# Graph attention: logits issued a slot ahead on PE, and the heads' operands written by two repeating DMAs per graph

## What was changed

On PE the logits of head `w + 1` are issued at the beginning of slot `w`, ahead of the turn and of the attention product; the logits of head 0 are issued in slot 7 of the iteration before. On DVE both maxima of a head now come with one weighted sum between them, and the leak of the head before comes after them; the split of queries and keys is done one slot earlier. The eleven DMAs per graph that wrote the heads' operands are two: the parts of a pair's graphs lie in adjoining rows (24 rows of queries, 24 of keys per graph), and each DMA repeats 24 rows for all 8 heads. `queriesT` now has a copy per head, with ones only in that head's rows. The set-up of the stage has more selects on GpSimd, and two wide copies on ACT.

```diff
+def query_row(b, k):
+    return (2 * b * PARTS + k) * HEADS
+
+def key_row(b, k):
+    return ((2 * b + 1) * PARTS + k) * HEADS
...
-        queriesT = two("c_queriesT", [P, NODES], BF16)
+        queriesT = two("c_queriesT", [P, HEADS, NODES], BF16)
...
-        HEAD_MOVES = HEADS + PARTS
+        HEAD_MOVES = 2
...
                         sp.wait_ge(keys, count(g, 8, back=2))
-                        own = 2 * HEADS * par(g)
-                        for h in range(HEADS):
-                            sp.dma_start(head_keys[par(g)][h:h + 65:32, h, :], qkT[own + h:own + h + 65:32, :]).then_inc(headed[par(g)], 16)
-                        for k in range(PARTS):
-                            row = 32 * k + HEADS
-                            sp.dma_start(queriesT[par(g)][row:row + HEADS, :], qkT[own + row:own + row + HEADS, :]).then_inc(headed[par(g)], 16)
+                        for to, first in ((queriesT, query_row(par(g), 0)), (head_keys, key_row(par(g), 0))):
+                            own = slice(first, first + PARTS * HEADS)
+                            sp.dma_start(to[par(g)][own, :, :], qkT[own, :].unsqueeze(1).to_broadcast([PARTS * HEADS, HEADS, NODES])).then_inc(headed[par(g)], 16)
...
             @block.vector
...
                         maxima(w, 0)
-                        weigh(g, n)
-                        if g and w:
-                            leak(w - 1)
                         if w == 5 and g0:
                             dve.wait_ge(stats, count(g0, 4, TILES))
                             dve.wait_ge(scale, count(g0, 4, back=2))
+                        weigh(g, n)
+                        maxima(w, 1)
+                        if w == 5 and (h := g0):
+                            for t in range(TILES):
+                                dve.bn_aggr(mv[par(h)][:, t, :], st[par(h)][:, t, :]).then_inc(stats, 1)
                         weigh(g, n + 1)
+                        if g and w:
+                            leak(w - 1)
+                        if n + 2 < end:
+                            weigh(g, n + 2)
...
-                        if w == 4 and (h := g3) and par(h):
+                        if w == 3 and (h := g3) and par(h):
                             dve.wait_ge(split, pairs(h, 5, 4))
...
-                        maxima(w, 1)
-                        if w == 5 and (h := g0):
-                            for t in range(TILES):
-                                dve.bn_aggr(mv[par(h)][:, t, :], st[par(h)][:, t, :]).then_inc(stats, 1)
-                        if n + 2 < end:
-                            weigh(g, n + 2)
...
             @block.scalar
...
-                            if w == 1:
+                            if w == 0:
                                 act.wait_ge(qk, pairs(g, 1))
...
-                            if w == 1 or w == 3:
-                                act.wait_ge(split, pairs(g, 5, w))
+                            if w == 0 or w == 2:
+                                act.wait_ge(split, pairs(g, 5, w + 1))
                                 act.copy(part[:, :], rest[:, :]).then_inc(split, 1)
...
             @block.tensor
...
-                    def logits(h):
-                        if g := g5:
+                    def logits(g, h):
+                        if g:
...
-                                mm = nc.tensor.matmul(p_k[h % 2][:, t * NODES:(t + 1) * NODES], queriesT[par(g)][:, t * P:(t + 1) * P],
+                                mm = nc.tensor.matmul(p_k[h % 2][:, t * NODES:(t + 1) * NODES], queriesT[par(g)][:, h, t * P:(t + 1) * P],
                                                       head_keys[par(g)][:, h, :], start=True, stop=True)
...
                     for w in range(8):
+                        logits(*((g5, w + 1) if w < 7 else (g4, 0)))
                         turn(w)
-                        logits(w)
-                        if w:
-                            attend(w - 1)
-                        if w % 2 == 0:
-                            value_rows(w // 2)
                         if w == 0 and (g := at(3)) and par(g):
...
                             mm.then_inc(qk, 1)
+                        if w:
+                            attend(w - 1)
+                        if w % 2 == 0:
+                            value_rows(w // 2)
...
 def gnn1_weights(...):
+            @block.scalar
+            def _(act):
+                act.wait_ge(picks, PICKS)
+                for b in range(2):
+                    act.copy(queriesT[b][:, :, :], pick_key[b][:, :].unsqueeze(2).to_broadcast([P, HEADS, NODES]))
...
```

More of the change, by code:

```diff
@@ L1 @@
+import itertools
 from contextlib import ExitStack
@@ L713, in body @@
                                     dve.bn_stats(st[par(h)][:, t, :], x[:, t * D:(t + 1) * D]).then_inc(stats, 1)
[L714 to L717, removed]
-                        if w == 4 and (h := g3) and par(h):
+                        if w == 2 and (h := g3) and par(h):
+                            dve.wait_ge(split, pairs(h, 5, 2))
+                            dve.scalar_tensor_tensor(out=rest[:, :], in0=part[:, :], scalar=part1[:, 0:1], in1=rest[:, :],
+                                                     op0=ALU.mult, op1=ALU.add).then_inc(split, 1)
+                        if w == 3 and (h := g3) and par(h):
                             dve.wait_ge(split, pairs(h, 5, 4))
@@ L826, in body @@
                 def body(at):
-                    g5, g6, g7 = at(5), at(6), at(7)
-                    def logits(h):
-                        if g := g5:
+                    g4, g5, g6, g7 = at(4), at(5), at(6), at(7)
+                    def logits(g, h):
+                        if g:
                             if h == 0:
@@ L926, in gnn1_weights @@
         query_ones = sb("w_query_ones", [1, P])
-        pick_key = sb("w_pick_key", [P, HEADS])
-        pick_query = sb("w_pick_query", [P, HEADS])
-        is_key = sb("w_is_key", [P, 1])
+        pick_key = [sb(f"w_pick_key{b}", [P, HEADS]) for b in range(2)]
+        pick_query = [sb(f"w_pick_query{b}", [P, HEADS]) for b in range(2)]
+        in_part = [sb(f"w_in_part{k}", [P, 4]) for k in range(PARTS)]
         p_w = [bank("w_pw0"), bank("w_pw1")]
@@ L933, in gnn1_weights @@
         picks, wide, products, steps = (sem(n) for n in ("w_picks", "w_wide", "w_products", "w_steps"))
+        PICKS = 6 + 4 * PARTS + 4
         with nc.Block() as block:
@@ L937, in _ @@
             def _(pool):
[L938 to L941, removed]
-                for k in range(PARTS):
[L943 to L950, removed]
+                for to in (*pick_key, *pick_query):
+                    pool.memset(to[:, :], 0.0).then_inc(picks, 1)
@@ new lines, in _ @@
+                for k in (1, 2):
+                    pool.memset(in_part[k][:, :], -1.0).then_inc(picks, 1)
+                n = 6
+                for k in range(PARTS):
+                    pool.wait_ge(picks, n)
+                    for b in range(2):
+                        for to, row in ((pick_key[b], key_row(b, k)), (pick_query[b], query_row(b, k))):
+                            pool.affine_select(out=to[:, :], in_=to[:, :], compare_op=ALU.not_equal, fill=1.0, base=-row,
+                                               pattern=[[-1, HEADS]], channel_multiplier=1).then_inc(picks, 1)
+                    n += 4
+                    if k:
+                        pool.affine_select(out=in_part[k][:, :], in_=in_part[k][:, :], compare_op=ALU.is_ge, fill=0.0, base=-k * HEADS,
+                                           pattern=[[-PARTS * HEADS, 4]], channel_multiplier=1).then_inc(picks, 1)
+                        pool.wait_ge(picks, n + 1)
+                        pool.affine_select(out=in_part[k][:, :], in_=in_part[k][:, :], compare_op=ALU.is_ge, fill=0.0, base=PARTS * HEADS - 1,
+                                           pattern=[[PARTS * HEADS, 4]], channel_multiplier=-1).then_inc(picks, 1)
+                        n += 2
@@ L951, in _ @@
+                assert n == PICKS
                 pool.memset(minus[:, :], -1.0)
-                pool.wait_ge(picks, 6 + 2 * PARTS)
+                pool.wait_ge(picks, PICKS)
                 for b in range(2):
                     pool.memset(V[b][:, :, :, D], 1.0)
-                    pool.tensor_copy(head_keys[b][:, :, :], pick_query[:, :].unsqueeze(2).to_broadcast([P, HEADS, NODES]))
+                    pool.tensor_copy(head_keys[b][:, :, :], pick_query[b][:, :].unsqueeze(2).to_broadcast([P, HEADS, NODES]))
@@ L963, in _ @@
                 dve.wait_ge(steps, 6)
-                for k in range(2 * PARTS):
-                    keys, queries = slice(16 * k, 16 * k + HEADS), slice(16 * k + HEADS, 16 * k + 2 * HEADS)
+                for b, k in itertools.product(range(2), range(PARTS)):
+                    keys, queries = (slice(row, row + HEADS) for row in (key_row(b, k), query_row(b, k)))
                     dve.tensor_copy(key_cols[:, keys], fc_b[:, :]).then_inc(wide, 1)
@@ L969, in _ @@
```

(6 more changed lines are left out.)

## The program it belongs to

```python
def _L1_gnn_ref(feats, adj_mat, fc_w, fc_b, q_w, q_b, k_w, k_b, fp_w, fp_b):
    feat_proj = (feats @ fc_w + fc_b).reshape(bs, n, HEADS, dim).transpose(0, 2, 1, 3)
    q = feat_proj @ q_w + q_b
    k = feat_proj @ k_w + k_b
    logits = q + jnp.swapaxes(k, -1, -2)
    masked = logits + (1.0 - adj_mat[:, None]) * NEG
    masked = jax.nn.leaky_relu(masked, negative_slope=0.01)
    attn = jax.nn.softmax(masked, axis=-1)
    out = attn @ feat_proj
    out = out.transpose(0, 2, 1, 3).reshape(bs, n, HEADS * dim)
    out = out @ fp_w + fp_b + feats
    return jax.nn.sigmoid(out)
...
x = x + _L1_gnn_ref(_layernorm(x, axis=-1), adj, ...)
```

## Where the time went without the edit

| | |
|---|---|
| time, median of 3 runs | 1666.63 us (1666.51 to 1670.59) |
| the profiled execution's own time | 1667.06 us |
| its span | 1665.4 us |
| PE (matmul) busy | 1374.2 us, 83% |
| PEld (weight load) busy | 1186.3 us, 71% |
| DVE busy | 1120.6 us, 67% |
| ACT busy | 971.5 us, 58% |
| POOL (GpSimd) busy | 560.3 us, 34% |

### Profiler output for the unedited kernel

How to read it: one execution, slowest core, us unless ns; L and a number is a source line. 1 busy time by engine, 2 the same in 40 slices (tenths; PEclk the granted TensorE clock), 3 DMA queues, 4 the chain that set the end, 5 groups by cost and what they waited for, 6 DMA issues and landing times. The chain is left out here.

```text
span 1665.4 us, 40034 instructions
## 1 busy us (share of the span) xinstructions
PE 1374.2 (83%) x9480; PEld 1186.3 (71%) x9481; DVE 1120.6 (67%) x4532; ACT 971.5 (58%) x2389; POOL 560.3 (34%) x877
## 2 busy tenths in 40 slices
PE   2999979998478888888888888878888499999950
PEld 1777779998257766767676777767777489999950
DVE  3999856665478888888888888866655444444425
ACT  1666646664277777777777777744444244444433
POOL 3887621111211111111111100017767545555540
PEclk9999989999589999999999999979998899999985
DMA  7322110000100000000000000033111322222239
GB/s 215 101 89 88 63 30 1 0 0 1 43 15 15 15 15 16 14 15 14 15 14 15 14 15 15 2 127 70 44 41 40 67 64 70 71 70 71 70 85 252
DMA packets 94616, 82.57 MB, mean 50 GB/s; under 512 B 11062, under 2 KB 79030, under 8 KB 94390
## 3 DMA queue, kind: packets, MB, share of 16 engines
q1 hardware_dynamic: 75302, 57.71, 12.4%
q0 software_dynamic: 8704, 17.91, 3.4%
q10 hardware_dynamic: 10512, 5.90, 1.4%
HBM read 56.50 MB, written 24.20 MB: 48 GB/s over the span
## 5 line engine op out<-in xcount | busy, mean ns | idle before, releaser
L880 PE MATMUL c_po<-c_V,c_ET 128*128 128x129 f32 x2048 | 279.9, 280 | 86.0 <-DVE c_z L685 83.6
L880 PEld LDWEIGHTS c_po<-c_V,c_ET 128*128 128x128 f32 x2048 | 249.4, 191 | 109.2 <-DVE c_z L685 67.7
L787 ACT ACTIVATE c_E<-c_L,c_shift 128x256 f32<-128x256 f32 x512 | 234.1, 511 | 1.4 <-DVE c_shift L740 1.4
L774 ACT COPY c_ET<-c_pe 128x512 f32<-128x512 f32 x256 | 149.3, 584 | 145.0 <-PE c_pe L103 143.7
L1514 ACT ACTIVATE e_hT<-e_ph,e_b 128x256 f32<-128x256 f32 x288 | 120.8, 471 | 170.1 <-PE e_ph L1544 168.6
L652 DVE CUSTOM_DVE_ANT_0 c_L<-c_pk,c_mask 128x256 f32<-128x256 f32 x512 | 208.5, 410 | 13.7 <-PE c_pk L838 13.7
L659 DVE SCALAR_TENSOR_TENSOR c_L<-c_L 128x512 f32<-128x512 f32 x256 | 175.3, 685 | 7.7 <-PE c_pk L838 3.3
L749 POOL TENSOR_TENSOR c_ve<-c_mv,lneps 128x2 f32<-128x2 f32 x32 | 16.3, 510 | 475.7 <-DVE c_mv L731 475.7
L1496 POOL DMA_INDIRECT rows_out<-e_y,e_to x144 | 140.4, 975 | 57.2 <-issue 57.2
L685 DVE SCALAR_TENSOR_TENSOR c_z<-c_po,c_inv,c_z 128x128 f32<-128x128 f32 x448 | 155.3, 347 | 2.2
L103 PEld LDWEIGHTS c_pe<-ident,c_E 128*128 128x128 f32 x1024 | 123.7, 142 | 45.8 <-issue 41.0
(11 more groups left out here) (220 smaller groups left out, 2626.0 us busy)
## 6 DMA issues: line engine op xcount, KB each, us to landing
e_xg<-rows_in SPq DMA_DIRECT2D x72, 129.0 KB
a_AT<-in_adjT SPq DMA_DIRECT2D x32, 256.0 KB, 2.7
WC<-in_WrT SPq DMA_DIRECT2D x32, 256.0 KB, 2.8
c_AN<-in_adj SPq DMA_DIRECT2D x32, 256.0 KB, 2.7
f_y<-rows_out SPq DMA_DIRECT2D x16, 512.0 KB, 6.1
X<-in_x SPq DMA_DIRECT2D x8, 512.0 KB, 7.3
c_head_keys<-c_qkT SPq DMA_DIRECT2D x256, 1.5 KB
out<-X ACTq DMA_DIRECT2D x8, 512.0 KB, 4.4
```

The costliest lines, as they stand in the source:

```text
L774: act.copy(ET[w % 2][:, :], p_e[w % 2][:, :]).then_inc(e_sb, 1)
L787: act.activation(E[par(g)][:, t, h, :], L[par(g)][:, t, h, :], ACT.Exp, bias=shift[par(g)][:, n:n + 1]).then_inc(exped, 1)
L880: mm = nc.tensor.matmul(p_o[i % 2][:, c:c + D + 1], ET[w % 2][:, (2 * k + m) * P:(2 * k + m + 1) * P], V[par(g)][:, m, n % HEADS, :], star ...
```

## Expected

Per four graphs the floor was PE's 68.3 us busy, with DVE's at 69.4. 1667 - 51 (loop) - 5 (stage fills) + 5 (set-up) gave about 1616 us, range 1592 to 1646.

## Measured

The edit saved 5.3% of the run time.

| | before | changed |
|---|---|---|
| time, median | 1666.57 us (4 runs, 1664.27 to 1670.59) | 1578.92 us (4 runs, 1575.32 to 1581.57) |
| profiled execution, its span | 1667.06 us, 1665.4 us | 1575.32 us, 1573.6 us |

The changed kernel takes 0.9469 of the time before (95% interval 0.945 to 0.9489): 88 us less by the medians, 91.8 us by the two profiled spans.

The account below looks back on a forecast made before the run.

Parts of the forecast that it names:

- the two terms of the start: Where the attention stage fills, a gain of 5 us; in its larger set-up, a charge of 5 us.
- DVE loses most of its wait for logits, and PE a like share of its own: Attention loop, 160 us: DVE loses most of 19.5 us waiting for logits, PE a like share of 22.6 for weighted sums.
- The 5.6 us where the loop turns: DVE's further wait in 160 us of the attention loop, 2.8 us at each turn, forecast to stay.
- Four graphs take 73.6 us, 6.4 less, 51 us over 32 graphs: Attention loop: one turn of four graphs falls from 80 us to about 73.6, saving 51 us over 32 graphs.
- DVE's floor of 69.4: Attention loop, per four graphs: DVE's 66.6 us busy plus 2.8 us at the turn.
- only one slot deep: Attention loop: the coupling of PE and DVE stays one slot deep, so four graphs were taken at about 73.6 us.
- 5 us gained where the stage fills: Start of the attention stage: PE waits 33.6 us for moves in four waits, engine and loads counted; 5 us gained.
- 5 us charged for the larger set-up, an estimate without a row: Attention set-up: more selects on GpSimd and two wide copies on ACT cost 5 us.
- In steady state the moves are hidden either way: Attention loop: four slots, some 10 us, between split and use hide the moves, before and after the change.
- The way to the other side, repeated moves that land too late, 1725 us: Attention loop: moves from 24 partitions land late, some 7 us per pair, 110 us back, about 1725 us; slower 0.07.

## Afterwards

### Why the prediction was wrong, though its mechanism was right

**The main cause.** PE makes the logits of a head one slot early, ahead of the attention product that waits for DVE, and the two engines nearly stop waiting for each other. In two loops of four graphs DVE's wait for logits went from 19.5 us to none, and PE's wait for weighted sums from 22.6 to 5.8 us; four graphs take 72.3 us instead of 81.1. With the logits alone put back to their old place in the slot, and all the rest of the change kept, the kernel took 1653.47 us, and the loop 81.4 us; the changed kernel takes 1578.92.

**What it needs.** The early logits pay in full only with the two repeating moves. With both new orders, but the eleven moves of before, the kernel took 1639.88 us, chiefly because PE stood 2.8 to 2.9 us for each pair of graphs until the moves had landed; its loop of four graphs took 78.5 us. The moves alone, with both orders put back, took 1653.43 us. Taken singly the two parts save 29 us and 16 us against 1669.12 on the same chip; together they save 88. The 43 us between are no third effect: one part makes the room that the other needs.

**Step by step.** The prediction was 1616 us, with a range down to 1592; the time lies 13 us below the range. The step that failed is the size of the loop's gain, and beside it the two terms of the start. Marks of the stretches below are the splits: DVE's instructions that write the last bf16 part of a pair's queries and keys, one for each of the sixteen pairs of graphs.

- *DVE loses most of its wait for logits, and PE a like share of its own.* Right, and more than that: DVE lost all of it, and PE 16.8 of 22.6 us in two loops, of which 2.5 came back as a wait for the bank of the logits. The 5.6 us where the loop turns stayed, as forecast (5.9).
- *Four graphs take 73.6 us, 6.4 less, 51 us over 32 graphs.* This is the term that was mis-sized most. The base was a window of 80 us that I took for one loop; a loop measured from split to split was 81.1. And I left 4.2 us above DVE's floor of 69.4 (its busy time and its gap where the loop turns) for a coupling "only one slot deep", a margin that no row gave. In the changed kernel DVE is 68.45 us busy and idle for 2.95 at the turn, 71.4 together, and the loop takes 72.3: 0.9 above it. The gain is 8.8 us per four graphs. In the trace, the 26 graphs between the third and the last split save 62.1 us, and the rest of the stage 5.9 us: 68.0 instead of 51.
- *5 us gained where the stage fills.* Mis-sized as well: the stretch from the first to the third split became 16.5 us shorter. PE alone, without its loads, had waited 16.5 us there for the moves, 10.6 at the first pair of graphs and 5.9 at the second; at the first pair the issue of eleven moves took 8.2 us in a row (434.67 to 442.86 us). The changed kernel has one such wait, of 5.0 us. With the moves alone the stretch became 13.3 us shorter, with the orders alone 5.8.
- *5 us charged for the larger set-up, an estimate without a row.* Wrong in its sign: the stretch up to the first split became 4.9 us shorter. From the set-up's first product to the first split it took 24.1 us in the kernel before and 24.0 in the kernel with both new orders over the set-up of before, and 19.1 in the changed kernel and in the three other measured kernels with the new set-up. So the set-up itself does it; how, is read from the trace in the part on the hardware below.
- *In steady state the moves are hidden either way.* Wrong for the eleven moves: between the split and the first logits a slot ahead lie 6.4 us in the changed kernel (626.49 to 632.84 us), and eleven issues alone take 7.6 us. I counted four slots of the old length, some 10 us; the room is 2.8 slots of the new length.
- *The way to the other side, repeated moves that land too late, 1725 us.* It did not come: the first pair's second move was there 2.0 us after its issue ended, and PE waits for no move in the loop.

The spans of the two profiled executions differ by 91.8 us, 41 more than forecast. The errors in the two terms of the start are 11.5 and 9.9 us, that in the loop with the rest of the stage is 17.0, the largest; the 2.4 us that are left lie in the layer behind the stage, which the change does not touch.

**What DVE's new order does.** With the leak put back before the second maximum, the kernel took 1597.46 us: 0.9565 of the kernel before beside it, where the changed kernel takes 0.9469 of its own, some 16 us less. PE then waits longer for the bank of the logits (9.6 us in two loops instead of 2.5), and four graphs take 74.4 us instead of 72.3. With the logits at their old place DVE's order makes no difference in the time (1653.47 us with it and 1653.43 without it; four graphs in 81.4 and 82.3).

**What bounds it now.** DVE, 68.45 us busy and 2.95 at the turn in 72.3, with PE, 67.96 us busy, close behind. That a shorter DVE would shorten the loop is argued from these numbers; no run tried it. Nor did a run take away the earlier split of queries and keys alone: that the early logits need it is argued from the 6.4 us of room that they have with it.

### What to carry to other kernels

Where two engines are each some 85% busy and each waits for the other, look for the product that stands in program order behind a wait it does not need, and issue it a slot earlier. Here the loop then came to 0.9 us above the fullest engine's busy time and its gap at the turn. Let the consumer free the bank early in its own slot: here that was worth 2.1 us per four graphs. Going a slot earlier takes time from whatever feeds that product: measure the whole chain from the last producer through the issue of the transfers to their landing, against the room that is left at the new slot length. And measure a loop's period between two marks of the same instruction, not in a window of round width.

### What the runs showed of the hardware that was not expected

**DVE held behind GpSimd, in the set-up of before.** Two copies of 128 x 8 elements on DVE, each 0.15 to 0.17 us beside other work, took 1.93 and 1.85 us while GpSimd wrote the operand (timeline of the kernel before):

```profile
412.30 1.89 POOL L955 CAST c_head_keys<-w_pick_query 128x2048 bf16<-128x2048 f32 x1
412.35 1.93 DVE L966 COPY w_key_cols<-w_fc_b 128x8 f32<-128x8 f32 x1
...
414.18 1.89 POOL L955 CAST c_head_keys<-w_pick_query 128x2048 bf16<-128x2048 f32 x1
...
414.24 1.85 DVE L966 COPY w_key_cols<-w_fc_b 128x8 f32<-128x8 f32 x1
```

PE waited for these copies, 2.56 us in one wait, and its granted clock, 0.88 on the mean of 410 to 418 us, was 0.50 (the level of 1.2 GHz) from 418 to 421. In the changed kernel GpSimd has more selects to make first, its cast begins at 413.85 us, when DVE is through with the small copies (412.9 us), PE does not wait, and its clock is 1.00 (2.4 GHz) over 410 to 418 us. The last sixteen products of the set-up then took 2.05 us instead of 3.79. A larger set-up became the shorter one. In the kernel with the new orders over the set-up of before, the two copies took 1.93 and 1.85 us again. The Trainium skill, page "SBUF — State Buffer", section "Who interferes with whom", says that DVE's copies can use a port pair shared with GpSimd and that whoever comes second is blocked for the whole instruction; the trace agrees.

**The same engines collide in the changed loop.** DVE's update of the graph's rows reads two tiles of SBUF. Its durations (min/median/max, ns), of before, of the changed kernel, and of the kernel with DVE's order put back:

```profile
L727 DVE SCALAR_TENSOR_TENSOR X<-c_th,X x32: 415/437/446, 510.1 to 1105.1; 128x256 f32 x20, 128x256 f32<-128x256 f32 x12
```

```profile
L740 DVE SCALAR_TENSOR_TENSOR X<-c_th,X x32: 414/916/976, 490.1 to 1015.7; 128x256 f32 x20, 128x256 f32<-128x256 f32 x12
```

```profile
L734 DVE SCALAR_TENSOR_TENSOR X<-c_th,X x32: 415/436/449, 493.2 to 1034.7; 128x256 f32 x20, 128x256 f32<-128x256 f32 x12
```

In the changed kernel it meets GpSimd's sum of the residual, and in the kernel before a GpSimd instruction on two numbers per partition, which is nearly as long:

```profile
611.36 0.72 POOL L766 TENSOR_TENSOR c_residual<-c_f,c_out_c 128x256 f32 x1
611.45 0.91 DVE L740 SCALAR_TENSOR_TENSOR X<-c_th,X 128x256 f32 x1
```

```profile
529.94 0.70 POOL L752 TENSOR_TENSOR c_rstd<-c_ve,mhalf 128x2 f32<-128x2 f32 x1 [0.18 <-POOL c_ve L749]
...
529.96 0.45 DVE L727 SCALAR_TENSOR_TENSOR X<-c_th,X 128x256 f32<-128x256 f32 x1
```

Its median is long in the three kernels with DVE's new order (916 ns in the changed one, 919 with PE's order put back, 915 with the eleven moves) and short in the three with the old order (437 ns before, 436 with DVE's order put back, 436 with the moves alone). In the changed kernel it is long for the first 24 graphs; for the last 8 no GpSimd instruction runs beside it and it takes 0.41 to 0.43 us. So it is the 128x256 partner that costs, and not any GpSimd instruction at work. That is 0.48 us per graph on the engine that is now the fullest, 1.9 us per four graphs; what the loop would gain without it no run shows. The same section of that page of the Trainium skill says that a DVE instruction with two SBUF inputs contends with a GpSimd instruction that reads SBUF; the rows beside the sum of the residual agree (0.91 us instead of 0.44), and beside the GpSimd instruction on two numbers per partition nothing was lost (0.45 us).

**DVE's gap where the loop turns.** Once per turn of the loop DVE stands idle for 2.8 to 3.1 us, in the kernel before and in the changed one alike (5.6 and 5.9 us in two loops). The trace puts it down to an exponential on ACT, but that had ended at 615.06 us in the changed kernel, and DVE began at 618.35; PE's logits were there at 615.93. What DVE waits for there stays open.
